# Two attentions and two feed-forwards on one core: first causal step by halves of queries, its maxima turned onto their own partitions

## The chip, the cores and the metric

The kernel runs on one core of a Trainium2 chip. The metric is the device time of one execution in microseconds; lower is better. The names are those of the profile: PE is TensorE, DVE VectorE, ACT ScalarE, POOL GpSimd and SP SyncE, whose queue issues most DMAs.

## The reference

The input x is 2 batches of 1024 tokens with 128 channels, f32. Four residual stages follow each other:

```python
x = x + _L0_attn_a_ref(_layernorm(x, axis=-1), L0_attn_a_W, L0_attn_a_b)
x = x + _L0_ffn_ref(_layernorm(x, axis=-1), L0_ffn_weight_q, L0_ffn_weight_scale, L0_ffn_bias)
x = x + _L0_attn_b_ref(_layernorm(x, axis=-1), ...)
x = x + _L0_ffn_ref(_layernorm(x, axis=-1), L0_ffn_weight_q, L0_ffn_weight_scale, L0_ffn_bias)
```

Attention a is causal, with 16 heads of 8 channels over 1024 tokens. The feed-forward quantises each row to int8 and multiplies it with an int8 weight of 128 x 128. Attention b has 16 heads of 64 channels; each token sees its own window of 128 tokens (causal) and 32 tokens of the whole sequence, picked by the largest scores of a scorer. The feed-forward after it has the same weights as the first.

## The kernel before

The work of each engine is one queue, written out ahead of time. A table of numbers gives every piece a time on one common scale, each engine's list is sorted by it, and semaphores hold the pieces together. The tables are `FIRST_F`, `PICKS_F`, `F_SECOND`, `B_PE` and its fellows; the functions `max_time`, `score_time` and `weigh_time` do the same for the causal steps. The numbers set the order only, not when anything runs.

**Causal steps.** A step is four heads of one batch, so there are eight (`STEPS_A`). Queries and keys lie in stacks `qst` and `kst` as three bf16 parts each, 72 rows, so that a product of bf16 matmuls is as exact as one in f32. A step first takes the row maxima: `maximum` on PE makes scores with the queries on the partitions, 22 units (`MAX_UNITS`) of 1 to 4 heads, in turn in two slots of two PSUM banks (`RING`), and DVE reduces each unit to `neg`. Units 0 to 5 hold queries 0 to 511, units 6 to 21 queries 512 to 1023. `split_maxima` splits `neg` into three bf16 parts, PE turns them (k == NM in `maximum`), `copy_rows` on DVE copies the turned rows to `nT`, and `load_rows` on SP brings them by DMA into rows 72 to 74 of `qst`, which meet rows of ones in `kst`. Then `score` makes scores with the keys on the partitions, 38 units in three banks, from which the maximum is already subtracted; `exponential` on ACT writes `probs`, POOL masks the diagonal blocks, `weigh` multiplies with the values in 12 groups, and `gather` turns the result back. The maxima of a step lie among the scores of the step before; for step 0 there is none before, and its maxima are mixed with the projections of batch 1 (`FIRST_AT`). `keep_busy` is filler: matmuls on constants whose result nobody reads. One stands ahead of each unit of maxima of step 0, six ahead of the turn of its rows and six ahead of its first score.

**Between the attentions.** Batch 0's feed-forward and scorer (`FIRST_F`) lie among the causal steps of batch 1; the choice of the 32 tokens (`PICKS_F`) and local step 0's projections lie in the last causal step.

**Local steps.** A local step is one window of 128 tokens, so there are sixteen. Their order on PE is `B_PE`: pg turns the picked probabilities, p0 to p3 turn the window's own by four heads each, s0 to s2 make the next step's scores, g and w0 to w3 weigh, q, k and v project ahead, and out is the output product. Turns and projections share banks 4 and 5 in alternation, so a turn waits until ACT has copied the bank used two turns earlier. The first scores of the local attention are entered `PROLOGUE_B` before the start of step 0.

## Time and profile before

| | us |
|---|---|
| time of the kernel before, median of 3 runs (lowest, highest) | 617.89 (616.46, 619.91) |
| the profiled execution, its own time | 614.38 |
| span of its instructions | 612.4 |
| busy in the span: PE, DVE, ACT, POOL | 561.5, 442.9, 406.0, 240.6 |
| mean granted TensorE clock (1 is full speed) | 0.973 |

The span runs from the first to the last instruction of the core. Times in rows count from its start. Busy time leaves waits out; a wait stands in brackets behind the instruction that it held up, with the instruction that ended it. A granted clock of 1.00 is 2.4 GHz, 0.50 is 1.2 GHz, and a number between means that the stretch has some of each.

### The profile page before, as it was taken

To read this page: it belongs to the slowest core of one execution; us is meant where nothing else is said; L and a number is where in the kernel's file an instruction comes from. 1 tells how busy PE (TensorE), PEld (TensorE's weight loads), DVE (VectorE), ACT (ScalarE), POOL (GpSimd) and SP (SyncE) were. 2 spreads that over 40 slices of the span, in tenths; PEclk is the share of its full clock that TensorE was granted. 3 is DMA by queue.
4 is the path that set the end of the run, shared out by engine and by line. 5 is a ranking of instruction groups with operands and counts; after the bars stand their busy time and mean duration, and the time that the engine had idled before them with its cause. 6 is when DMAs were issued, how large, how long until landed. Compare 5 with 4: busy or idle time off the path is not lost.

```text
span 612.4 us, 13347 instructions
## 1 busy us (share of the span) xinstructions
PE 561.5 (92%) x4840; PEld 349.3 (57%) x4840; DVE 442.9 (72%) x1263; ACT 406.0 (66%) x902; POOL 240.6 (39%) x470
## 2 busy tenths in 40 slices
PE   6898999999999898999988999999999999999973
PEld 2453434444444343423556777687778778777753
DVE  5777678788789988868477768469936667567565
ACT  4862567676667675798465677766567777677762
POOL 2253525132232443515021856874234353352422
PEclk8898699999999999999998999999999999999988
DMA  3340504154504140000000000000000000000000
GB/s 106 90 60 23 66 3 65 17 88 138 71 20 61 26 56 3 2 1 2 2 2 1 2 2 2 1 2 2 2 1 2 2 19 2 2 19 2 1 19 17
DMA packets 14565, 15.27 MB, mean 25 GB/s; under 512 B 2878, under 2 KB 10049, under 8 KB 14501
## 3 DMA queue, kind: packets, MB, share of 16 engines
q1 hardware_dynamic: 13951, 14.17, 12.4%
q8 instruction: 38, 0.62, 0.4%
q10 hardware_dynamic: 550, 0.26, 0.2%
q14 instruction: 26, 0.21, 0.1%
HBM read 3.67 MB, written 1.05 MB: 8 GB/s over the span
## 4 chain that ended last, share of the span: by engine, by line
PE 64%; DVE 18%; ACT 10%; issue 4%; POOL 3%; DMA 1%; POOLq 0%; DVEq 0%; ACTq 0%
PE PS L1652 9%; PE PS L1608 8%; PE PS L1631 7%; PE PS L1762 6%; DVE neg L953 5%; PE PS L1784 5%; PE PS L1799 4%; PE PS L1831 4%; PE PS L1758 4%; PE PS L1840 3%; PE PS L1822 2%; ACT pr L1471 2%; PE PS L1611 2%; ACT probs L1391 2%; DVE sums L1177 1%
## 5 line engine op out<-in xcount | busy, mean ns | idle before, releaser
L1391 ACT ACTIVATE probs<-PS 128x512 f32<-128x512 f32 (+1 forms) x304 | 156.7, 579 | 86.8 <-PE PS L1631 86.2
L953 DVE TENSOR_REDUCE neg<-PS 128x1 f32<-128x640 f32 (+7 forms) x176 | 174.1, 1025 | 39.0 <-PE PS L1611 38.1
L743 POOL TENSOR_SCALAR_AFFINE_SELECT probs<-probs 128x128 f32<-128x128 f32 (+2 forms) x176 | 60.2, 347 | 146.2 <-ACT probs L1391 141.1
L1471 ACT ACTIVATE pr<-pr,nmin 128x160 f32<-128x160 f32 x256 | 88.0, 419 | 25.7 <-DVE nmin L1165 25.7
L1608 PE MATMUL PS<-kst,qst 72*128 72x512 bf16 (+3 forms) x384 | 99.0, 336 | 6.5 <-DVE neg L953 4.8
L1631 PE MATMUL PS<-qst,kst 75*128 75x512 bf16 (+3 forms) x384 | 97.4, 334 | 3.0 <-ACT probs L1391 2.6
L1165 DVE CUSTOM_DVE_ANT_0 pr<-PS,masks 128x160 f32<-128x160 f32 x256 | 65.0, 319 | 24.9 <-PE PS L1784 24.6
L1652 PE MATMUL PS<-probs,va 128*9 128x512 f32 (+3 forms) x768 | 75.0, 492 | 2.9 <-ACT oT L1405 2.8
L1177 DVE TENSOR_REDUCE sums<-pr 128x6 f32<-128x960 f32 (+1 forms) x48 | 49.9, 1040 | 36.9 <-ACT pr L1471 36.1
L1608 PEld LDWEIGHTS PS<-kst,qst 72*128 72x128 bf16 x384 | 34.1, 100 | 52.3 <-DVE neg L953 25.1
L861 POOL TENSOR_TENSOR pr<-pr,inv 128x768 f32<-128x768 f32 (+1 forms) x42 | 56.5, 1344 | 0.0
L1631 PEld LDWEIGHTS PS<-qst,kst 75*128 75x128 bf16 x384 | 32.6, 100 | 39.2 <-ACT probs L1391 25.4
L860 POOL TENSOR_TENSOR prg<-pr,inv 128x192 f32<-128x192 f32 (+1 forms) x42 | 20.3, 482 | 87.3 <-DVE inv L1179 87.1
L1611 PE MATMUL PS<-causal,identb 128*128 128x128 bf16 x256 | 53.6, 224 | 0.0
L1784 PE MATMUL PS<-kT,qT 64*128 64x160 f32 x512 | 45.0, 317 | 0.7 <-DVE vg L1136 0.7
L1450 ACT ACTIVATE pT<-PS 128x512 f32<-128x512 f32 x64 | 36.1, 594 | 12.6 <-PE PS L1799 12.6
L1799 PE MATMUL PS<-ident,pr 128*128 128x128 f32 x256 | 38.0, 285 | 3.7 <-ACT pgT L1447 3.0
L1784 PEld LDWEIGHTS PS<-kT,qT 64*128 64x128 f32 x512 | 37.3, 193 | 6.5 <-issue 5.6
L1831 PE MATMUL PS<-pT,vw 128*64 128x128 f32 x512 | 38.2, 282 | 0.2 <-ACT pT L1450 0.2
L1762 PE MATMUL PS<-hT,wq 128*128 128x128 f32 x256 | 36.9, 287 | 0.3 <-ACT probs L1391 0.3
L1840 PEld LDWEIGHTS PS<-wo,boT 128*128 128x128 f32 x256 | 30.8, 192 | 10.1 <-issue 6.6
L1611 PEld LDWEIGHTS PS<-causal,identb 128*128 128x128 bf16 x256 | 25.4, 99 | 18.8 <-issue 2.4
(212 smaller groups left out, 849.9 us busy)
## 6 DMA issues: line engine op xcount, KB each, us to landing
qst<-parts SPq DMA_DIRECT2D x63, 64.0 KB
kst<-parts SPq DMA_DIRECT2D x63, 64.0 KB
out_dram<-xs SPq DMA_DIRECT2D x3, 256.0 KB, 2.2
qst<-partsr SPq DMA_DIRECT2D x6, 96.0 KB
kst<-partsr SPq DMA_DIRECT2D x6, 96.0 KB
xs<-in_L_attn_a_x_dram SPq DMA_DIRECT2D x2, 256.0 KB, 3.5
xs<-in_L_attn_a_x_dram SPq DMA_DIRECT2D x1, 512.0 KB, 6.1
wk<-in_L_attn_b_w_k_dram SPq DMA_DIRECT2D x1, 512.0 KB, 5.2
```

What stands on the lines that cost most here:

```text
L953: dve.tensor_reduce(neg[:, q % 2, h0:h0 + nh, t], src, X, ALU.max, negate=True).then_inc(max_drained, 1)
L1165: ins = dve.tensor_tensor_reduce(pr[par][:, h0 + h], PS[:, slot + h % 2, KEYS * (h // 2):KEYS * (h // 2 + 1)], masks[at[0]][:, at[1]], 1.0 ...
L1391: act.activation(probs[:, at % PROB_SLOTS, 0:nh * wide], PS[:, SCORE_BANK[q, u], 0:nh * wide], ACT.Exp).then_inc(exped, 1)
L1471: ins = act.activation(pr[par][:, h], pr[par][:, h], ACT.Exp, bias=nmin[:, par, h:h + 1], scale=-1.0)
L1608: mm = pe.matmul(PS[:, bank, at:at + ws], qst[i][0:ROWS, h, P * t:P * (t + 1)], kst[i][0:ROWS, h, s0:s0 + ws], start=True, stop=not last_p ...
L1611: mm = pe.matmul(PS[:, bank, at + ws - P:at + ws], identb[:], causal[:], start=False, stop=True)
L1631: mm = pe.matmul(PS[:, bank, n * wide:(n + 1) * wide], kst[i][0:MROWS, h0 + n, P * j:P * (j + 1)], qst[i][0:MROWS, h0 + n, lo_:lo_ + wide] ...
L1652: mm = pe.matmul(PS[32 * h:32 * h + VCOLS, 7, lo_ - BANK * c:BANK], va[:, q // GROUPS, q % GROUPS, j, h], probs[:, s, (h % per) * wide:(h ...
L1762: mm = pe.matmul(bank[:, P * r:P * (r + 1)], (wq if name[0] == "q" else wk)[:, c:c + P], h, start=True, stop=True)
L1784: mm = pe.matmul(PS[:, slot + half, KEYS * k:KEYS * (k + 1)], qT[rows, par, h0 // 2 + k], kT[rows, par, h0 // 2 + k], start=True, stop=True)
L1799: mm = pe.transpose(bank[:, P * r:P * (r + 1)], src, ident[:])
L1831: mm = pe.matmul(out_of(s, g, r), vw[:, s % 2, 4 * g + r], pT[:, 4 * g + r], start=False, stop=True, skip_group_check=True)
```

## The change

It has three parts, and all else stays.

1. **Causal step 0 by halves of queries.** After unit 5 of the maxima, those of queries 0 to 511 are split into parts (`nfirst`) by themselves, and after unit 21 the other half. Sixteen small turns per half (one for each head and tile) put the three parts of a row onto partitions 96 to 98 of a ring slot; `take_first_rows` on ACT copies them from there into rows 96 to 98 of `qst[0]`, two copies per half. No DMA is left in it for step 0, whose scores contract 99 rows instead of 75; POOL fills rows 64 to 95 of both stacks with zeros and rows 96 to 98 of `kst[0]` with ones at the start, and SP's DMAs of constant rows wait for the first two fills. The 11 score units and 4 weighing groups of queries 0 to 511 are entered before the other half's maxima are finished or right behind them. The projections of batch 1 are entered closer together, the quantised weight's cast, turn and copy go behind them. The second batch's statistics on DVE go among the first splits, its root and reciprocal behind the third unit of maxima. The filler stays ahead of the first six units and goes everywhere else. POOL makes the low parts of batch 1 later.
2. **Tables between the attentions.** Parts of `FIRST_F` from the turn of the quantised rows on are entered 0.8 to 9.6 earlier on the scale, `PICKS_F` 5.5 earlier, and the local attention's first scores and softmax 3.5 earlier. Some entries of `F_SECOND` move by a microsecond or two.
3. **Local steps.** On PE, s0 goes ahead of p1; ACT's and DVE's tables follow.

```diff
 def score_time(q, u):
+    if q == 0 and u < FIRST_SCORES:
+        return MAX_START + 13.0 + 0.6 * u
     return start_a(q) + STEP_A * SCORE_AT[u]
 def weigh_time(q, g):
+    if q == 0 and g < HALF:
+        return STEP_START - 7.0 + 2.0 * g
     return start_a(q) + STEP_A * WEIGH_AT[g]
-FIRST_AT = [("v", (0, 0), 2.0), ("v", (0, 1), 3.5), ("wq", 0, 5.0), ("hT", (1, 0), 5.6), ("hT", (1, 1), 6.6), ("q", (1, 0), 8.0),
-            ("q", (1, 1), 9.5), ("k", (1, 0), 11.0), ("k", (1, 1), 12.5), ("v", (1, 0), 14.0), ("v", (1, 1), 15.5)]
+FIRST_AT = [("v", (0, 0), 2.0), ("v", (0, 1), 3.5), ("hT", (1, 0), 4.7), ("hT", (1, 1), 5.6), ("q", (1, 0), 6.6),
+            ("q", (1, 1), 7.6), ("k", (1, 0), 8.6), ("k", (1, 1), 9.6), ("v", (1, 0), 10.6), ("v", (1, 1), 11.6), ("wq", 0, 12.4)]
-PROLOGUE_B = 14.0
+PROLOGUE_B = 17.5
-    items += [(start_a(STEPS_A - 1) + 1.0 + offset, "f", name, 0) for name, offset in PICKS_F[engine]]
+    items += [(start_a(STEPS_A - 1) - 4.5 + offset, "f", name, 0) for name, offset in PICKS_F[engine]]
-B_PE = [("pg", 0.0), ("p0", 0.45), ("p1", 0.95), ("s0", 1.5), ("s1", 2.5), ("g", 3.55), ("w0", 4.6), ("w1", 5.15), ("p2", 5.75),
+B_PE = [("pg", 0.0), ("p0", 0.45), ("s0", 0.95), ("p1", 1.6), ("s1", 2.5), ("g", 3.55), ("w0", 4.6), ("w1", 5.15), ("p2", 5.75),
-            load_rows(0)
+            pool.wait_ge(strip_made, 3)
+            for n, stack in enumerate((qst[0], kst[0])):
+                if n:
+                    pool.wait_ge(first_filled, n)
+                pool.memset(stack[64:FIRST_ROW].rearrange("p h s -> p (h s)").bitcast(F32), 0.0).then_inc(first_filled, 1)
+            pool.wait_ge(first_filled, 2)
+            pool.memset(kst[0][FIRST_ROW:FIRST_ROW + PARTS], 1.0).then_inc(first_filled, 1)
+            def take_first_rows(half):
+                r = RING["half", (0, half)]
+                act.wait_ge(first_turned_rows, half + 1)
+                for two in range(2):
+                    act.activation(qst[0][FIRST_ROW:FIRST_ROW + PARTS, 2 * two:2 * two + 2, BANK * half:BANK * (half + 1)],
+                                   PS[FIRST_ROW:FIRST_ROW + PARTS, 2 * (r % 2) + two, :].bitcast(BF16).rearrange("p (h s) -> p h s", h=2),
+                                   ACT.Copy).then_inc(first_rows, 1)
+            def first_rows_of(half):
+                r = RING["half", (0, half)]
+                turn_free(r)
+                pe.wait_ge(neg_chain, 4 * half + 4)
+                for h in range(QUAD):
+                    for t in range(HALF):
+                        mm = pe.transpose(PS[FIRST_ROW:FIRST_ROW + PARTS, 2 * (r % 2) + h // 2, 0:BANK].bitcast(BF16)[:, BANK * (h % 2) + P * t:BANK * (h % 2) + P * (t + 1)],
+                                          nfirst[:, half, :, h, t], identb[:])
+                mm.then_inc(first_turned_rows, 1)
-                if q == 0:
+                if q == 0 and k < FIRST_HALF:
                     keep_busy(1, 2 * s)
-                if (q, u) == (0, 0):
-                    keep_busy(6).then_inc(kept_busy, 1)
```

PE's queue around the first score, before the change. L1608 and L1611 are the maxima (here step 1's), L1526 is filler, L1631 is a score of step 0.

```order
L1608 MATMUL PS<-kst_106,qst_103 128x512
L1611 MATMUL PS<-causal,identb 128x128
L1526 MATMUL PS<-causal,identb 128x512 x6
L1631 MATMUL PS<-qst_102,kst_105 128x512
L1608 MATMUL PS<-kst_106,qst_103 128x512
L1611 MATMUL PS<-causal,identb 128x128
L1608 MATMUL PS<-kst_106,qst_103 128x512
L1611 MATMUL PS<-causal,identb 128x128
L1631 MATMUL PS<-qst_102,kst_105 128x512 x2
L1608 MATMUL PS<-kst_106,qst_103 128x512
```

PE's queue around the first score in the changed kernel: L1678 and L1681 are the maxima (here still step 0's), L1703 a score, L1927 the turn of the quantised weight.

```order
L1678 MATMUL PS<-kst_107,qst_104 128x512
L1678 MATMUL PS<-kst_107,qst_104 128x384
L1681 MATMUL PS<-causal,identb 128x128
L1927 MATMUL PS<-identb,wbf 128x128
L1703 MATMUL PS<-qst_104,kst_107 128x512
L1678 MATMUL PS<-kst_107,qst_104 128x512
L1678 MATMUL PS<-kst_107,qst_104 128x384
L1681 MATMUL PS<-causal,identb 128x128
L1703 MATMUL PS<-qst_104,kst_107 128x512 x2
L1678 MATMUL PS<-kst_107,qst_104 128x512
L1678 MATMUL PS<-kst_107,qst_104 128x384
L1681 MATMUL PS<-causal,identb 128x128
```

The first scores of step 0 now lie among its own last maxima, behind the turn of the weight, and the filler ahead of them is gone.

ACT's queue ahead of the first exponentials, before the change. L1361 and L1362 are the weight's cast and copy, L1313 the copies of batch 1's turned rows, L1317 to L1339 its projections, L1391 the exponentials.

```order
L1361 ACTIVATE wbf<-w_145 128x128
L1362 ACTIVATE wqT<-PS 128x128
L1313 ACTIVATE ahT<-PS 128x512 x2
L1317 ACTIVATE qk<-PS,bcol 128x512 x2
L1327 ACTIVATE parts_130<-qk 128x512 x2
L1322 ACTIVATE qk<-PS,bcol 128x512 x2
L1327 ACTIVATE parts_130<-qk 128x512 x2
L1332 ACTIVATE parts_130<-rest 128x512 x2
L1339 ACTIVATE va<-PS 128x4x4x8 x8
L1332 ACTIVATE parts_130<-rest 128x512 x2
L1391 ACT_TABLE_LOAD
L1391 ACTIVATE probs<-PS 128x512 x4
```

The same place of ACT in the changed kernel; L1362 is `take_first_rows`, L1448 the exponentials.

```order
L1362 ACTIVATE qst_104<-PS 3x2x512 x2
L1372 ACTIVATE qk<-PS,bcol 128x512 x2
L1382 ACTIVATE parts_132<-qk 128x512 x2
L1377 ACTIVATE qk<-PS,bcol 128x512 x2
L1382 ACTIVATE parts_132<-qk 128x512 x2
L1387 ACTIVATE parts_132<-rest 128x512 x2
L1394 ACTIVATE va<-PS 128x4x4x8 x8
L1387 ACTIVATE parts_132<-rest 128x512 x2
L1438 ACTIVATE wbf<-w_147 128x128
L1439 ACTIVATE wqT<-PS 128x128
L1448 ACT_TABLE_LOAD
L1448 ACTIVATE probs<-PS 128x512 x4
```

The two copies of maxima stand ahead of all projections of batch 1, and the weight's cast and copy behind them.

PE's queue in a local step, before. L1799 are turns, of the picked probabilities (prg) and of the window's own (pr); L1784 are the next step's scores.

```order
L1840 MATMUL PS<-wo,boT 128x128 x8
L1799 MATMUL PS<-ident,prg_113 128x128 x4
L1799 MATMUL PS<-ident,pr_111 128x128 x8
L1784 MATMUL PS<-kT,qT 128x160 x12
L1822 MATMUL PS<-pgT,vg_128 64x128 x16
L1831 MATMUL PS<-pT,vw 64x128 x8
L1799 MATMUL PS<-ident,pr_111 128x128 x8
```

The same place in the changed kernel (L1871 turns, L1856 scores).

```order
L1912 MATMUL PS<-wo,boT 128x128 x8
L1871 MATMUL PS<-ident,prg_115 128x128 x4
L1871 MATMUL PS<-ident,pr_113 128x128 x4
L1856 MATMUL PS<-kT,qT 128x160 x6
L1871 MATMUL PS<-ident,pr_113 128x128 x4
L1856 MATMUL PS<-kT,qT 128x160 x6
L1894 MATMUL PS<-pgT,vg_130 64x128 x16
L1903 MATMUL PS<-pT,vw 64x128 x8
L1871 MATMUL PS<-ident,pr_113 128x128 x8
```

Eight turns in one piece and twelve score matmuls in one piece have become pieces of four and six in alternation, the scores ahead of the second four turns.

## Rows read from the trace of the kernel before

**Rows 1.** Page part 5, the maxima: busy us, mean ns, idle before, releaser.

```profile
...
L953 DVE TENSOR_REDUCE neg<-PS 128x1 f32<-128x640 f32 (+7 forms) x176 | 174.1, 1025 | 39.0 <-PE PS L1611 38.1
...
```

**Rows 2.** Windows: busy us (instructions) of PE, PEld, DVE, ACT, POOL; granted clock; DMA.

```profile
...
50.00:60.00 10.00, 8.13 (x45) 3.76 (x46) 8.17 (x13) 0.13 (x1) 4.50 (x4) 0.86 0.08 24
60.00:70.00 10.00, 9.07 (x42) 4.64 (x41) 6.61 (x8) 6.06 (x12) 4.81 (x13) 0.67 0.54 70
70.00:80.00 10.00, 9.77 (x67) 3.36 (x65) 5.82 (x7) 5.69 (x12) 3.09 (x5) 0.79 0.35 42
290.00:350.00 60.00, 53.54 (x484) 37.91 (x483) 40.98 (x156) 34.58 (x81) 18.53 (x39) 0.97 0.01 2
...
420.00:500.00 80.00, 77.81 (x807) 62.48 (x804) 54.80 (x236) 54.90 (x133) 28.36 (x52) 1.00 0.01 2
...
```

**Rows 3.** Timeline of DVE, 20 to 62: start, us, instruction, [idle before, releaser].

```profile
...
22.61 0.64 DVE L936 TENSOR_SCALAR root_t<-mv 128x8 f32<-128x8 f32 x1
...
24.29 2.67 DVE L953 TENSOR_REDUCE neg<-PS 128x4 f32<-128x512 f32 x3
...
37.36 1.69 DVE L953 TENSOR_REDUCE neg<-PS 128x1 f32<-128x640 f32 x2 [0.64 <-PE PS L1611]
...
43.81 1.09 DVE L953 TENSOR_REDUCE neg<-PS 128x1 f32<-128x896 f32 x1 [0.27 <-PE PS L1611]
...
47.72 4.61 DVE L953 TENSOR_REDUCE neg<-PS 128x1 f32<-128x1024 f32 x4 [0.22 <-PE PS L1611]
...
54.03 3.65 DVE L953 TENSOR_REDUCE neg<-PS 128x4 f32<-128x512 f32 x4 [0.25 <-PE PS L1611]
...
```

**Rows 4.** Timeline of ACT, 20 to 62.

```profile
...
24.54 3.18 ACT L1307 ACTIVATE xn<-xs,first_shift,rstd 128x128 f32<-128x128 f32 x8
...
35.25 0.60 ACT L1313 ACTIVATE ahT<-PS 128x512 f32<-128x512 f32 x1 [0.94 <-PE PS L1534]
...
47.66 1.17 ACT L1332 ACTIVATE parts<-rest 128x512 bf16<-128x512 f32 x2
48.84 1.28 ACT L1391 ACT_TABLE_LOAD   x1
60.83 0.60 ACT L1391 ACTIVATE probs<-PS 128x512 f32<-128x512 f32 x1 [10.70 <-PE PS L1631]
...
```

**Rows 5.** Timeline of PE, 50 to 80.

```profile
...
57.66 2.76 PE L1526 MATMUL PS<-causal,identb 128*128 128x512 bf16 x6
...
68.86 1.06 PE L1631 MATMUL PS<-qst,kst 75*128 75x512 bf16 x2
...
71.03 1.90 PE L1652 MATMUL PS<-probs,va 128*9 128x512 f32 x8
...
75.75 1.48 PE L1652 MATMUL PS<-probs,va 128*9 128x384 f32 x24
...
```

**Rows 6.** Timeline of SP's DMA issues, 50 to 60.

```profile
...
53.81 2.61 SPq L647 DMA_DIRECT2D qst<-nT  x3
...
```

**Rows 7.** ACT by shape: nearest row to the copy of 3 x 1024.

```profile
...
L1408 ACT ACTIVATE xqT<-PS 128x1024 bf16<-128x1024 bf16 x2 | 2.0, 1020 | 0.8 <-PE PS L1674 0.8
...
```

**Rows 8.** Timeline of POOL, 2 to 24.

```profile
...
22.08 2.26 POOL L707 TENSOR_TENSOR rest<-qk,parts 128x512 f32<-128x512 f32 x2 [17.67 <-ACT parts L1327]
```

**Rows 9.** Timeline of PE, 300 to 335.

```profile
...
314.30 0.40 PE L1631 MATMUL PS<-qst,kst 75*128 75x128 bf16 x4 [1.24 <-ACT probs L1391]
...
325.00 0.66 PE L1799 MATMUL PS<-ident,prg 128*128 128x128 f32 x4 [2.00 <-DVE pr L1183]
...
326.97 3.49 PE L1784 MATMUL PS<-kT,qT 64*128 64x160 f32 x24
...
```

**Rows 10.** Timeline of DVE, 240 to 325.

```profile
...
243.22 0.47 DVE L1046 BATCH_NORM_STATS2 raw<-xs 128x6 f32<-128x128 f32 x2
...
322.99 0.82 DVE L1177 TENSOR_REDUCE sums<-pr 128x4 f32<-128x640 f32 x1 [2.25 <-ACT pr L1471]
...
```

**Rows 11.** PE's waits, 325 to 590: total us, times, longest.

```profile
...
PE PS L1799 <- ACT pgT L1447: 3.0, 12, 0.3
...
```

More of the change, by code:

```diff
@@ L26 @@
 MROWS = ROWS + PARTS
+FIRST_ROW = 96
 COPIES = PARTS * QUAD * HD_A
@@ L303 @@
         COUNT[_name, _at] = len(COUNT)
+        RING[_name, _at] = len(RING_KEYS)
+        RING_KEYS.append((_name, _at))
+    elif _name == "half":
         RING[_name, _at] = len(RING_KEYS)
@@ L708, in first_rest, with first_low @@
                                            ALU.subtract).then_inc(rest_made[i][side], 1)
-            def first_low(i):
-                for side in range(2):
+            def first_low(i, sides=range(2)):
+                for side in sides:
                     for k in range(2):
@@ L1382, in _ @@
                             first_values(i, k)
+                if i == 1:
+                    act.wait_ge(w64_in, 16)
+                    act.activation(wbf[:], w64[:, :, 0], ACT.Copy).then_inc(w_cast, 1)
+                    act.activation(wqT[:], ready(act, ("wq",))[:, 0:P // 2].bitcast(BF16), ACT.Copy).then_inc(taken_by(("wq",)), 1)
             def exponential(q, u):
@@ L1481, in _ @@
             for what, name, at in ACT_ORDER:
-                if what == "a":
+                if name == "half":
+                    take_first_rows(1)
+                elif what == "a":
                     (exponential if name == "exp" else copy_out)(*at)
@@ L1509, in turn_free @@
                         taken(pe, before)
+                    elif before[0] == "half":
+                        pe.wait_ge(first_rows, 2 * before[1][1] + 2)
                     else:
```

136 lines of the change are left out of this document (82 added, 54 removed), and 4 rows, old and new, of the table F_SECOND.

## The prediction

> **What bounds the kernel now.** I read the page first, then windows of ten microseconds, then the timeline of each engine where PE stops. After 90 us PE is busy nearly throughout: 77.81 of 80 us in the stretch of local steps [rows 2]. Two places are not like that. The first is the opening of the first causal step. DVE takes the maxima one unit after the other; its last four end at 52.33 [rows 3]. Until the maxima of all queries are known no score can be made, and ACT, done with the projections at 48.83 and with its table load at 50.12, sits idle for 10.70 us until the first score comes at 60.83 [rows 4]. Between lie the split into three parts, one turn, a DVE copy, three DMA issues that take 2.61 us [rows 6] and six filler matmuls that hold PE from 57.66 to 60.4 [rows 5]. TensorE's clock is part of the price: 0.67 and 0.79 granted from 60 to 80 us, that is 1.2 instead of 2.4 GHz for about half of that time, after PE had stood idle in parts between 50 and 64 [rows 2]. The second place is the pass from the causal to the local attention: from 290 to 350 PE is busy 53.54 of 60 us at a granted clock of 0.97, so 6.5 us idle and 60 x 0.03, about 1.6 us, to the clock [rows 2]. The largest waits are 2.00 us for the last softmax piece of local step 0 and 1.24 us for an exponential that stands behind the local ones on ACT [rows 9]; DVE itself waited 2.25 us for ACT's last exponentials [rows 10]. In the local steps one small wait comes back: PE for ACT's copy of the picked probabilities, 3.0 us in 12 times [rows 11].
>
> **The first causal step.** The work by units: a step's 22 reductions cost DVE 174.1 / 8 = 21.8 us [rows 1]; the first six (queries 0 to 511) cost about 6.1 of it, the other sixteen 15.7, of which the trace has the last four at 4.61 [rows 3].
>
> First half. The second batch's statistics go into gaps of DVE, so the maxima start at about 21.3 instead of 24.29. Its root and reciprocal (22.61 to 24.29, 1.7 us [rows 3]) now stand behind the third unit. So six units end at 21.3 + 6.1 + 1.7 + 0.4 of waits = 29.5, the split (0.9) at 30.4. ACT gets the second batch's shift 1.7 us later than before, and its 3.18 us of normalising with it [rows 4]; the quantised weight's cast and copy, which it did before the turns' copies, move behind the projections and give that back. So the copy that ended at 35.85 [rows 4] ends at about 35.2. PE's queue has the first query product ahead of the sixteen small turns, so these end at about 36.7, although the split was ready at 30.4. ACT's two copies of 3 x 1024 have no row; the floor is 0.60 each (512 elements, rows 4), the nearest row is 1.02 (1024 elements, [rows 7]), and I take 2 x 1.02: 39.0. Behind these copies ACT queues the second batch's queries and all that follows, and one slot of the two-slot ring is held until they end, so the tenth unit of maxima starts at 39.7, where it started at 37.36 [rows 3].
>
> Second half. ACT works through the projections without a gap, twelve copies of 512 columns at 0.57 (two took 1.17, [rows 4]) and the values at about 1.3: 39.0 + 8.1 = 47.1 (before: 48.83), then cast and copy of the weight, 48.2. PE's queue has the weight's turn, and DVE's the clearing of the output bank, ahead of the sixteenth unit: it starts at 48.7, before at 43.81 [rows 3]. The table load of 1.28 us [rows 4] lets the first exponential start at 49.5, eleven us earlier than now; eleven score units alternate on PE with the last six maxima. These wait a little for each other, and the maxima end at 56.8 instead of 52.33. A page of the Trainium skill speaks against the table load's price: "ScalarE: Activation LUTs", section "What ACT_TABLE_LOAD costs", adds a drain to the load, 2.66 us in all. Here the load starts 0.01 us after the instruction before it has ended and is followed by idle time, so the row can't exclude a drain behind it. By the Trainium skill's figure the exponentials and what waits for them come 1.4 us later, and the whole sum would be 6.5 us instead of 7.9.
>
> Then: split 57.6, sixteen turns 58.7, three groups of weighing 60.1, step 1's first unit on DVE at 60.75, before at 54.03 [rows 3]. It is 6.7 us late here. But the eleven score units that used to lie among step 1's first ten maxima are gone. Those ten cost DVE 3.65 for four [rows 3] and about 1.02 each for six [rows 1], 9.8 in all: the first score of the second half comes at 70.7. Before it came at 68.86 [rows 5]. Behind it the queue is unchanged but for four groups of weighing, 0.97 at full clock for the first (1.90 at half) and 1.41 for three, 2.4 us [rows 5], which are already done. From 68.86 to the end of step 1's maxima near 86.1 PE had 17.3 us, of which 5.4 at half clock (2.7 lost); without these and without the 2.4 it needs 12.2, and DVE's other twelve units need 21.8 - 9.8 = 12.0. Bound by both, with a few waits and part of the slow clock left, I put the point of 86.1 at 84.1: **gain 2.0**, with bounds of -3 (all of it at the slow clock) and +6 (below). Three POOL fills (32 x 2048 twice, 3 x 4096) are priced at nothing: POOL idles 17.67 us before 22.08 [rows 8]. SP's constant rows wait for two of them but are far ahead of the first parts.
>
> **The pass.** The unit exponentials of local step 0 are cut into threes among the causal ones, and the last four come in one piece ahead of ACT's query and key copies instead of behind them. DVE's 2.25 us wait [rows 10] and PE's 2.00 us behind it should go, and with that idle time the slow clock that followed it: 24 score matmuls took 3.49 us right after it [rows 9]. That is 2.0 + 1.6. Of the 1.24 us wait and the other small ones I count 0.4. **Gain 4.0**, bounds 1 and 6.4 (most of 6.5 + 1.6 gone, with the later waits kept). The feed-forward work between is moved 1.6 to 8 us forward. DVE is near its limit in that stretch; four pairs of statistics (0.47 + 0.25 each, [rows 10]) and small pieces now fall earlier into it. Bounds 0 and 2.8 lost; I take **0.5 lost**, as POOL and ACT pieces, not DVE's sum, changed there.
>
> **The local steps.** Twelve score matmuls are cut in two sixes, and the first six go ahead of the second turn. They need neither the bank that ACT frees nor what it copies, so the 0.25 us wait is covered in nearly each of the 12 cases [rows 11]. Bounds 0 and 3.0; **gain 2.4**, since the copy for the second quarter comes half a microsecond later but is wanted three later.
>
> **Sum.** 2.0 + 4.0 - 0.5 + 2.4 = 7.9 us. The profiled execution took 614.38 (its span is 612.4), 3.5 under the median of 617.89 of the runs shown. So 606.5 for an execution like it and **610.0** for the median.
>
> **Rivals.**
> 1. *The forecast*, 0.55, 606 to 613.
> 2. *The first step pays in full*, 0.15. If ACT reaches the projections' end early enough that neither the ring slot nor the weight's turn holds the maxima, they end at 52.3 as now; rows and turns take 2.9, ten units 9.8, so the second half's scores start at 65.0, 3.9 before now, with 2.4 less work and 2.7 less lost to the clock: 8 to 9 instead of 2. Total about 14, so 604. For it: DVE has 39.0 us of idle time over all maxima, nearly all for PE [rows 1]. Against: the single queue of ACT, counted above.
> 3. *The packing doesn't show*, 0.20. The waits of the pass only move to the next link (POOL, or causal exponentials behind local ones), and the first step breaks even; what is left is the local steps' 2.4: 615.5.
> 4. *The clock makes it slower*, 0.10. The change takes away sixteen fillers among the maxima and twelve at two stops, and puts four stops of PE (31 to 35, 45 to 47, 56 to 58, 61 on) where filler ran. In this trace half clock followed such stops [rows 2]. If 1.2 GHz holds from 48 on, scores, weighing and turns cost 4.8 more and the second half's scores start at 75.5; PE's 12.2 us behind them reach 87.7 at full clock, 1.6 later than now. Every further us at half clock costs 0.5. To be slower by 0.5% it must eat the other gains of 5.9 too, so it decides where half clock lasts past about 90 us: then 621 and more. The Trainium skill, "TensorE: Matmul & The Clock Gate", section "What's actually happening", has the same rule: "the default state is throttled, and activity releases the throttle." The trace agrees with it by its granted 0.67 and 0.79 after the stops [rows 2].
>
> **How the numbers follow.** The point is that of case 1. About 0.5%, 3.1 us, is what a measurement of this kernel can tell from no change. Faster by more than that: nearly all of 1 and 2, 0.69. Same: most of 3 and the edge of 1, 0.20. Slower: 4 and a little of 3, 0.11. The range, 602.5 to 617.5, leaves out case 4 and the far end of case 2; the forecast's own is 606 to 613.
>
> **What would show it.** First exponential at 49 to 50 us; DVE's last maxima of step 0 at 56 to 57.5, the tenth unit near 39.7, the sixteenth near 48.7; the second half's first score at 70 to 71; no wait of 2 us and no half clock between 315 and 330; PE's wait for the copy of picked probabilities under 0.7 in all. The prediction is wrong if maxima of step 0 end near 52, if the clock stays at half after 80, or if the pass still has over 4 us of idle PE.

## Result and profile after

The kernel became slower. After took 640.34 us (median of 4 runs, 636.85 to 647.41), before 618.88 us (median of 4, 616.46 to 619.91); the ratio is 1.0334, 95% interval 1.0275 to 1.0393. Forecast were 610.0 us and a range of 602.5 to 617.5. One of the four runs of after, 647.41, was in the slower state and is left out of the ratio. The profiled execution of after took 636.85 us (span 634.9), the one of before 614.38 (span 612.4): 22.5 us in the spans.

To see where they lie, the fastest way is one instruction that both kernels have at regular places. ACT copies each causal step's outputs in two halves (`oT`, sixteen in all), and each local step's (`boT`, sixteen). This table is worked out from the starts of these copies in the two profiled executions:

| copy | before | after | after is late by |
|---|---|---|---|
| causal step 0, first half | 78.56 | 69.62 | -8.9 |
| step 0, second half | 98.21 | 111.08 | 12.9 |
| step 1 first half, step 4 first half | 108.09, 194.22 | 120.69, 206.81 | 12.6, 12.6 |
| step 5, second half | 250.58 | 268.67 | 18.1 |
| step 6, second half | 282.29 | 299.93 | 17.6 |
| step 7, first half | 290.73 | 315.71 | 25.0 |
| step 7, second half | 321.25 | 348.15 | 26.9 |
| local step 0 | 336.60 | 359.85 | 23.2 |
| local step 15 | 600.35 | 622.79 | 22.4 |

So in these two executions the first causal step lost 12.6 us, the stretch from there to 315 us 12.4 more, the packed pass gave 1.7 back, and the local steps 0.8. Two of these numbers need care. Of the 12.4, 3.4 come between 207 and 243 us, ahead of the moved work: PE waits 1.82 us at 224.91 and half clock follows from 226.2 to 236.5. The kernel before has the same wait at 212.32, with full clock behind it in this execution. And nearly all of the local steps' 0.8 lies in the last interval between two copies (12.32 against 13.10), where before had half clock from 593.1 to 596.5; over the fourteen intervals ahead of it both kernels take 250.6.

The windows of after answer to [rows 2] (their columns: length, busy us of PE, PEld, DVE, ACT and POOL with instructions, granted clock, DMA):

```profile
50.00:60.00 10.00, 7.17 (x46) 3.25 (x48) 7.82 (x9) 9.23 (x23) 4.14 (x12) 1.00 0.55 68
60.00:70.00 10.00, 5.66 (x57) 3.31 (x50) 4.93 (x6) 2.30 (x3) 7.52 (x9) 0.66 0.48 60
70.00:80.00 10.00, 7.56 (x43) 3.04 (x41) 9.50 (x11) 0.22 (x1) 0.00 (x0) 0.80 0.00 0
80.00:90.00 10.00, 10.00 (x32) 4.26 (x30) 6.92 (x8) 5.54 (x10) 0.00 (x0) 0.50 0.01 2
...
290.00:350.00 60.00, 52.26 (x360) 28.62 (x353) 33.96 (x84) 33.27 (x73) 12.67 (x36) 0.89 0.01 2
420.00:500.00 80.00, 79.14 (x759) 61.55 (x760) 57.74 (x226) 51.41 (x123) 34.52 (x50) 1.00 0.01 2
```

The reader is to see three things. ACT is busy from 50 to 60, where it had stood idle: the early exponentials came. From 70 to 80 DVE is the busy engine (9.50 of 10) and ACT does nothing. From 80 to 90 PE is busy all the time at a granted clock of 0.50, 1.2 GHz (half clock lies from 62.4 to 69.2 and from 76.1 to 93.1); before had 1.00 there (9.86 us busy with 77 matmuls, now 32). Then DVE's timeline of after (start, us, instruction, idle time before it and who ended it), which answers to [rows 3]:

```profile
6.77 5.09 DVE L934 TENSOR_SCALAR xn<-xs,mv,rstd 128x128 f32<-128x128 f32 x4
...
26.22 2.79 DVE L993 TENSOR_REDUCE neg<-PS 128x4 f32<-128x512 f32 x3
...
42.77 0.82 DVE L993 TENSOR_REDUCE neg<-PS 128x1 f32<-128x640 f32 x1 [6.46 <-PE PS L1681]
...
53.18 0.48 DVE L1024 MEMSET PS<- 128x512 f32 x1 [1.54 <-ACT wqT L1439]
...
55.83 5.61 DVE L993 TENSOR_REDUCE neg<-PS 128x1 f32<-128x896 f32 x5 [0.23 <-PE PS L1681]
61.48 1.12 DVE L1005 CAST nfirst<-neg 128x16 bf16<-128x16 f32 x1
62.64 0.65 DVE L1007 TENSOR_TENSOR nrestf<-neg,nfirst 128x16 f32<-128x16 f32 x1
63.32 0.65 DVE L1009 CAST nfirst<-nrestf 128x16 bf16<-128x16 f32 x1
64.00 1.07 DVE L1011 TENSOR_TENSOR nfirst<-nrestf,nfirst 128x16 bf16<-128x16 f32 x1
70.11 2.77 DVE L993 TENSOR_REDUCE neg<-PS 128x4 f32<-128x512 f32 x3 [5.04 <-PE PS L1681]
```

Two groups are many times longer than they should be. Four normalisings at 6.77 take 5.09 us; the kernel before has the same four in 1.12. The second split of the maxima, from 61.48, takes 3.6 us; the first one (33.19 to 33.99, same shapes) took 0.17 or 0.18 each, 0.8 in all. POOL's timeline of after has what ran beside them:

```profile
4.46 1.80 POOL L728 MEMSET qst<- 32x2048 f32 x1
6.31 1.80 POOL L728 MEMSET kst<- 32x2048 f32 x1
8.17 3.54 POOL L730 MEMSET kst<- 3x4096 bf16 x1
...
60.30 2.27 POOL L749 TENSOR_TENSOR parts<-rest,parts 128x512 bf16<-128x512 f32 x2
62.53 1.40 POOL L762 TENSOR_TENSOR xs<-xs,bv 128x256 f32<-128x256 f32 x2
63.89 2.27 POOL L749 TENSOR_TENSOR parts<-rest,parts 128x512 bf16<-128x512 f32 x2
```

The last fill ends at 11.71, the normalisings at 11.86. Not everything on DVE was slowed: the four statistics beside the first fill (4.41 to 5.28) took 0.87 us as before. In the kernel before POOL's subtractions waited for the split to be done; the change took that wait away. ACT's timeline of after, beside [rows 4]:

```profile
42.33 1.93 ACT L1362 ACTIVATE qst<-PS 3x1024 bf16<-3x1024 bf16 x2 [3.26 <-PE PS L1643]
...
53.02 1.28 ACT L1448 ACT_TABLE_LOAD   x1
54.31 5.32 ACT L1448 ACTIVATE probs<-PS 128x512 f32<-128x512 f32 x11
67.12 1.93 ACT L1362 ACTIVATE qst<-PS 3x1024 bf16<-3x1024 bf16 x2 [7.49 <-PE PS L1643]
...
80.99 1.09 ACT L1448 ACTIVATE probs<-PS 128x512 f32<-128x512 f32 x2 [10.76 <-PE PS L1703]
```

Eleven exponentials start at 54.31, before 60.83. But behind them ACT stands 7.49 and 10.76 us. The gap of 10.70 us [rows 4] was not filled, it was moved behind eleven exponentials. PE's timeline of after, beside [rows 9]:

```profile
65.22 1.54 PE L1643 MATMUL PS<-identb,nfirst 128*3 128x128 bf16 x13 [4.34 <-DVE nfirst L1011]
...
307.05 0.38 PE L1784 MATMUL PS<-indexf,ones 1*128 1x32 f32 x2 [2.40 <-issue]
...
341.71 1.57 PE L1834 MATMUL PS<-hT,wq 128*128 128x128 f32 x8 [2.01 <-ACT probs L1448]
```

The wait of 4.34 us is the slow split. The one of 2.40 us is new: the product that spreads the picked tokens' indices over the partitions stands in PE's queue before DVE has found them (DVE writes the last index at 306.67). The 2.00 us wait of [rows 9] is gone from its place and stands, as 2.01, before a query product of the local attention, behind ACT's causal exponentials.

### The profile page after: what moved, and what is told of

It is laid out like the page before. It is cut to its first block, busy times and chain, and to the rows that moved or that the text cites. A ratio compares the mean times of both kernels' runs of the same rounds, so it can differ in the third digit from the quotient of the medians.

```text
span 634.9 us, 13360 instructions
## 1 busy us (share of the span) xinstructions
PE 576.1 (91%) x4843; PEld 355.1 (56%) x4843; DVE 451.2 (71%) x1266; ACT 409.6 (65%) x906; POOL 247.3 (39%) x473
## 4 chain that ended last, share of the span: by engine, by line
PE 65%; DVE 16%; ACT 11%; issue 4%; POOL 2%; DMA 1%; POOLq 0%; DVEq 0%; ACTq 0%
PE PS L1724 10%; PE PS L1703 8%; PE PS L1678 7%; PE PS L1834 7%; DVE neg L993 6%; PE PS L1856 6%; PE PS L1871 4%; PE PS L1903 4%; PE PS L1830 4%; PE PS L1912 3%; ACT pr L1528 2%; PE PS L1894 2%; PE PS L1681 2%; ACT probs L1448 1%; PE PS L1739 1%
## 5 line engine op out<-in xcount | busy, mean ns | idle before, releaser
L1448 ACT ACTIVATE probs<-PS 128x512 f32<-128x512 f32 (+1 forms) x304 | 157.2, 580 | 92.6 <-PE PS L1703 91.5
L1678 PE MATMUL PS<-kst,qst 72*128 72x512 bf16 (+3 forms) x384 | 102.3, 346 | 7.8 <-DVE neg L993 6.1
L1703 PE MATMUL PS<-qst,kst 75*128 75x512 bf16 (+7 forms) x384 | 101.3, 344 | 3.5 <-ACT probs L1448 3.2
L1724 PE MATMUL PS<-probs,va 128*9 128x512 f32 (+3 forms) x768 | 80.0, 519 | 2.3 <-ACT oT L1462 1.4
L1678 PEld LDWEIGHTS PS<-kst,qst 72*128 72x128 bf16 x384 | 34.3, 101 | 56.5 <-DVE neg L993 27.8
L1703 PEld LDWEIGHTS PS<-qst,kst 75*128 75x128 bf16 (+1 forms) x384 | 33.1, 101 | 40.2 <-ACT probs L1448 26.4
L1681 PE MATMUL PS<-causal,identb 128*128 128x128 bf16 x256 | 54.3, 226 | 0.0
L1856 PE MATMUL PS<-kT,qT 64*128 64x160 f32 x512 | 47.8, 315 | 0.8 <-DVE vw L1194 0.5
L1856 PEld LDWEIGHTS PS<-kT,qT 64*128 64x128 f32 x512 | 36.2, 186 | 10.2 <-issue 8.1
L1834 PE MATMUL PS<-hT,wq 128*128 128x128 f32 x256 | 38.9, 298 | 2.0 <-ACT probs L1448 2.0
L1871 PE MATMUL PS<-ident,pr 128*128 128x128 f32 x256 | 38.0, 280 | 1.2 <-ACT xqT L1465 0.7
L1834 PEld LDWEIGHTS PS<-hT,wq 128*128 128x128 f32 x256 | 33.3, 202 | 8.3 <-issue 5.9
L1681 PEld LDWEIGHTS PS<-causal,identb 128*128 128x128 bf16 x256 | 25.9, 101 | 20.2 <-issue 5.2
```

What stands on the lines that cost most here:

```text
L1448: act.activation(probs[:, at % PROB_SLOTS, 0:nh * wide], PS[:, SCORE_BANK[q, u], 0:nh * wide], ACT.Exp).then_inc(exped, 1)
L1678: mm = pe.matmul(PS[:, bank, at:at + ws], qst[i][0:ROWS, h, P * t:P * (t + 1)], kst[i][0:ROWS, h, s0:s0 + ws], start=True, stop=not last_p ...
L1681: mm = pe.matmul(PS[:, bank, at + ws - P:at + ws], identb[:], causal[:], start=False, stop=True)
L1703: mm = pe.matmul(PS[:, bank, n * wide:(n + 1) * wide], kst[i][0:rows, h0 + n, P * j:P * (j + 1)], qst[i][0:rows, h0 + n, lo_:lo_ + wide], ...
L1724: mm = pe.matmul(PS[32 * h:32 * h + VCOLS, 7, lo_ - BANK * c:BANK], va[:, q // GROUPS, q % GROUPS, j, h], probs[:, s, (h % per) * wide:(h ...
L1834: mm = pe.matmul(bank[:, P * r:P * (r + 1)], (wq if name[0] == "q" else wk)[:, c:c + P], h, start=True, stop=True)
```

## The experiments

Before and after differ in three parts that can be built one by one, so the first three kernels are the parts alone, and the fourth takes the two costs away that POOL's timeline suggests.

**Halves only.** In the changed kernel the feed-forward numbers (`FIRST_F`, `PICKS_F`, `F_SECOND`, `PROLOGUE_B`) and the local orders are put back.

> The first causal step by halves alone, with the order numbers of the feed-forward work, of the start of the local attention and of the local steps as before. Theory A (the loss lies mostly in the first causal step, 12.9 us by the trace when step 0's last output copy ends): about 630 us, ratio 1.020, and its trace shows the same 4.8 us delay until the first maxima, a second split of 3 to 4 us and half clock past 85 us. Theory B (the halves themselves break even, and the loss is made by their meeting with the moved feed-forward work): 616 to 621, ratio 0.995 to 1.003.

Measured: 633.19 us, ratio 1.0233 (1.0174 to 1.0292). Theory A. The copies are 16.3 us late from step 1 on and stay so to 307 us, half clock lasts to 97 us, and DVE's split takes 0.23, 1.07, 0.65 and 0.65 us.

**Orders only.**

```diff
-PROLOGUE_B = 14.0
+PROLOGUE_B = 17.5
-    items += [(start_a(STEPS_A - 1) + 1.0 + offset, "f", name, 0) for name, offset in PICKS_F[engine]]
+    items += [(start_a(STEPS_A - 1) - 4.5 + offset, "f", name, 0) for name, offset in PICKS_F[engine]]
```

and the tables `FIRST_F` and `F_SECOND` of the changed kernel, on the kernel before.

> Only the order numbers of the feed-forward work, of the indices of the picked tokens and of the start of the local attention, on the kernel before. Theory A (they carry a loss of their own: the trace of after has a wait of 2.40 us for the indices and half clock from 308 to 319 us behind it, and lags 14 us more at 350 us than at 200 us): 625 to 632 us. Theory B (the lag in that stretch is luck of the clock, which the first step's shift sets off): 615 to 620, with the wait of 2 us in front of the last softmax piece gone.

Measured: 625.07, ratio 1.0103 (1.0041 to 1.0165), at A's lower edge. Its copies are 1.8 us late up to 229 us, 8.1 at 270, 14.0 at 304.71 and 10.3 at local step 0. PE's timeline shows the places:

```profile
255.52 1.09 PE L1667 MATMUL PS<-ident,oT 128*128 128x128 f32 x8 [1.83 <-DVE neg L953]
...
296.46 0.38 PE L1712 MATMUL PS<-indexf,ones 1*128 1x32 f32 x2 [2.41 <-issue]
...
330.50 1.16 PE L1762 MATMUL PS<-hT,wq 128*128 128x128 f32 x8 [2.00 <-ACT probs L1391]
```

The first comes from DVE's queue: the shift of the second norm stands there 1.92 us for POOL's Newton steps (0.66 in the kernel before), with PE's maxima behind it:

```profile
254.42 0.31 DVE L1051 SCALAR_TENSOR_TENSOR shift<-mv,roots 128x8 f32<-128x8 f32 x2 [1.92 <-POOL roots L395]
```

Half clock followed from 257 to 267 and from 298 to 308.

**Local steps only.** `B_PE`, `B_ACT` and `B_DVE` of the changed kernel on the kernel before.

> Only the local steps' order (first six score matmuls ahead of the second turn) on the kernel before. Theory A: 616.5, that is 2.4 us faster, since PE's wait for the copy of the picked probabilities (3.0 us in all) goes; the traces of before and after, 4.4 us nearer at the end than at 350 us, allow up to 4. Theory B: the wait only moves to the next instruction, 618.9, no change.

Measured: 618.73 us, ratio 1.0002 (0.9971 to 1.0033). Theory B by the time, though not by its reason. PE's waits in its local steps no longer have the copy of the picked probabilities; instead one wait has grown from 0.4 us to this:

```profile
PE PS L1712 <- DVE indexf L1116: 2.0, 1, 2.0
```

And the wait that went was worth little. PE's timeline of one local step in the kernel before, then in this one:

```profile
508.56 0.60 PE L1799 MATMUL PS<-ident,pr 128*128 128x128 f32 x4
509.41 0.66 PE L1799 MATMUL PS<-ident,pr 128*128 128x128 f32 x4 [0.25 <-ACT pgT L1447]
510.00 1.90 PE L1784 MATMUL PS<-kT,qT 64*128 64x160 f32 x24
511.83 1.10 PE L1822 MATMUL PS<-pgT,vg 64*64 64x128 f32 x32
```

```profile
514.65 0.60 PE L1799 MATMUL PS<-ident,pr 128*128 128x128 f32 x4
515.18 1.09 PE L1784 MATMUL PS<-kT,qT 64*128 64x160 f32 x12
516.20 0.66 PE L1799 MATMUL PS<-ident,pr 128*128 128x128 f32 x4
516.78 1.09 PE L1784 MATMUL PS<-kT,qT 64*128 64x160 f32 x12
517.80 1.10 PE L1822 MATMUL PS<-pgT,vg 64*64 64x128 f32 x32
```

From the first of these rows to the last it is 3.27 us before and 3.15 now: two blocks of twelve scores take 1.02 + 1.02, one block of 24 took 1.83, so the cut costs 0.21, where the wait's end brought the second turn 0.32 closer. That is 0.12 us in this step. It would be 1.9 in sixteen steps like it, and the wait for the indices eats 1.6. But the steps are not all alike. By the `boT` copies, intervals of 16.62 us become 16.50, two of 17.62 become 17.92, one of 18.37 becomes 18.64, and the last one, 11.91 at full clock in the orders-only kernel, takes 12.32 in after, also at full clock.

The three parts alone lose 13.7, lose 5.6 and gain 0.8 us against the kernel before run beside them (619.49), 18.5 in sum; together they lose 21.5. So 3 us are not explained by the parts one by one.

**POOL's work out of DVE's way.** On the changed kernel:

```diff
+            pool.memset(kst[0][64:FIRST_ROW + PARTS].rearrange("p h s -> p (h s)").bitcast(F32), TWO_ONES).then_inc(first_filled, 1)
-            for n, stack in enumerate((qst[0], kst[0])):
...
+            dve.memset(qst[0][64:FIRST_ROW].rearrange("p h s -> p (h s)").bitcast(F32), 0.0).then_inc(first_filled, 1)
...
                 elif name == "low":
+                    pool.wait_ge(neg_chain, 8)
                     first_low(1, at)
```

(The keys' rows 75 to 95 hold ones instead of zeros; the queries' rows there are zero.)

> The changed kernel with two of its costs taken away: the fills (one POOL fill of 35 x 2048 instead of three that take 7.2 us, the other one on DVE before its input is there) and POOL's last subtractions and value biases kept behind the second split of the maxima. Theory A (DVE's 5.09 us for four normalisings and 3.5 us for the second split are POOL's doing, and part of the slow clock follows from the stop of PE behind the split): both go back to 1.1 and 0.9 us, first maxima at 21.5, split done by 57.5, and the time is 625 to 633 (the 4.8 and 2.6 us, and 0 to 8 us of half clock). Theory B (the operations of DVE are long for a reason of their own, such as operands or clock): they stay long, 638 to 641.

Measured: 633.50, ratio to before 1.0220 (1.0158 to 1.0282), that is 6.8 us less than after's 640.34 (7.5 by what each lost to the kernel before run beside it); half a microsecond over A's range, clearly not B. DVE's rows are back:

```profile
6.78 1.11 DVE L931 TENSOR_SCALAR xn<-xs,mv,rstd 128x128 f32<-128x128 f32 x4
...
62.98 0.18 DVE L1005 TENSOR_TENSOR nrestf<-neg,nfirst 128x16 f32<-128x16 f32 x1
```

But the split is done at 63.6 instead of 57.5, since PE, at half clock from 50 to 67 us, now paces the last maxima, and half clock is back from 74 to 91. By the copies this kernel is still 10.8 us late. The next kernels test that.

**Fillers.** On the kernel just described:

```diff
-                if q == 0 and k < FIRST_HALF:
+                if q == 0 or (q == 1 and k < 10):
                     keep_busy(1, 2 * s)
...
                 turn_free(r)
+                if half == 1:
+                    keep_busy(6, 2 * (r % 2))
                 pe.wait_ge(neg_chain, 4 * half + 4)
```

> The changed kernel with the fills and POOL's subtractions mended as in the run before it, and with filler matmuls put back: one ahead of each unit of maxima of step 0 and of step 1's first ten, and six ahead of the turns of the second half's maxima. Theory A (what is left of the first step's loss is the clock: half clock from 50 to 66 and from 74 to 90 us, where PE paces the maxima): most of it goes, the maxima of step 0 end near 57, the second half's first score comes at 69 to 71, and the time is 622 to 626. Theory B (the filler costs PE as much as the clock gives, or the clock stays at half with it): 632 to 636.

Measured: 626.19, ratio 1.0135 (1.0076 to 1.0194). Theory A within 0.2 us. It is 7.3 us less than without fillers; against the kernel before run beside each it lost 8.2 where that one lost 14.0, so 5.9. Between 42 and 212 us no stretch is at half clock. The copies are 1.4 us late instead of 10.8. The maxima of step 0 end at 60.1, though, not near 57, and the second half's first score is at 74.52:

```profile
52.75 3.81 ACT L1446 ACTIVATE probs<-PS 128x512 f32<-128x512 f32 x8
...
74.94 0.60 ACT L1446 ACTIVATE probs<-PS 128x512 f32<-128x512 f32 x1 [10.18 <-PE PS L1703]
```

**Indices later.** The orders-only kernel with `- 2.5` where the picks had `- 4.5`.

> The orders alone on the kernel before, but the work on the picked tokens' indices moved 3.5 us forward instead of 5.5. Theory A (the 2.41 us for which PE stands at the product that spreads the indices, and the ten microseconds of half clock behind it, come from this piece standing ahead of DVE's search): the wait goes, and 625.1 becomes 618 to 621. Theory B (half clock comes anyway, at another place): 623 to 626.

Measured: 620.87, ratio 1.0017 (0.9976 to 1.0058). Theory A. The wait before the spreading product is 0.71 us instead of 2.41, and no half clock follows it.

```profile
296.47 0.37 PE L1712 MATMUL PS<-indexf,ones 1*128 1x32 f32 x2 [0.71 <-issue]
```

**Pass and local steps, first feed-forward numbers as before.**

> The kernel before with the start of the local attention and the second batch's numbers as in the changed kernel, the picked tokens' work 3.5 us forward and the local steps' order; the first feed-forward numbers and the first causal step as before. Theory A (the packed pass gains the 3.8 us by which the orders-only kernel came nearer between 321 and 347 us, and the local steps lose nothing once the spreading of the indices waits longer): 615 to 616. Theory B (those 3.8 us were a part of what had been lost just ahead of them): 618 to 620.

Measured: 625.80, ratio 1.0136 (1.0094 to 1.0178). Both theories missed. With the first feed-forward numbers of before DVE's search ends 3.4 us later, counted from step 6's last copy, and the product moved forward finds a longer wait:

```profile
293.37 0.60 PE L1712 MATMUL PS<-indexf,ones 1*128 1x32 f32 x2 [4.09 <-issue]
```

Half clock runs from 292.6 to 306.3, and the copies go from 0.6 us late to 11.8, of which the pass gives 3.7 back. So the same move of the picks costs 1.2 us from step 6's last copy to step 7's first in the run just before and 5.6 here. The two differ in what stands in DVE's queue, and in the local orders.

**First feed-forward numbers only.** `FIRST_F` on the kernel before.

> The kernel before with the first feed-forward numbers alone. Theory A (DVE stands 1.92 us for POOL's Newton steps at the shift of the second norm, PE 1.83 us behind it, and 11 us of half clock follow; by the copies of the outputs 5.8 us): 624 to 625. Theory B (that was the picks' doing, and these numbers are harmless): 618 to 620.

Measured: 620.18, ratio 1.0042 (1.0007 to 1.0077): at B's edge, a loss of 0.1 to 0.8%. It does not settle A's reason. In its profile PE was already at half clock from 247 to 264 us, came late to the place of the wait and found DVE ready; the wait of 1.83 us is not there. Whether these numbers cost anything by it at full clock stays open.

**Scores earlier.** On the filler kernel, the scores and weighing of step 0's second half are taken up to 6 us earlier:

```diff
+def earlier(q, at):
+    return at - 0.2 * (1.0 - (at - 0.27) / 0.73) if q == 0 and at < 1.0 else at
```

> The kernel of the run with fillers, with the scores and the weighing of step 0's second half taken up earlier among step 1's maxima (6 us earlier at the first, in proportion less towards the step's end), so that they no longer stand behind ten of these. Theory A (what the halves still lack is that ACT's gap only moved: 10.18 us idle before the second half's first exponential): that exponential comes at 67 to 69 instead of 74.94, the end of step 0 up to 4 us sooner, and the time is 622 to 624. Theory B (DVE's reductions set the end of step 1's maxima, and the earlier scores only hold them up): 626 or slower.

Measured: 625.70, ratio 1.0116 (1.0074 to 1.0157), against 626.19 without: same. The second half's first exponential comes at 69.30, a little later than theory A says, and the time is 1.7 us above A's range and 0.3 under B's 626. ACT's gap shrinks from 10.18 to 5.93 us, and DVE's reductions of step 1 end at 86.4 instead of 87.1, though step 0's ended 1.4 sooner (58.75 against 60.14). So 4 us less of a gap on ACT bought nothing that the time shows; it is not the bound here.

**The kernel before, filled where PE waits.**

```diff
+STOPS = {(5, 6): 7, (6, 0): 3, (6, 5): 2, (6, 6): 3}
...
-                if q == 0:
+                if q == 0 or (q == 1 and k < 10):
                     keep_busy(1, 2 * s)
+                if (q, k) in STOPS:
+                    keep_busy(STOPS[q, k], 2 * s)
```

> The kernel before with filler matmuls where PE waits: one ahead of each of step 1's first ten units, seven ahead of the unit for which it waits 1.82 us near 212, three, three and two ahead of three units of the next step. Theory A (the clock falls after such waits, in some runs at 64 to 74 us and in others at 206 to 222 and 246 to 262; by the copies of the outputs a stretch costs 3 to 8 us): with all of them filled 612 to 614. Theory B (filler only takes time from PE, or the clock falls nonetheless): 618 to 621.

Measured: 615.02, ratio 0.9930 (0.9895 to 0.9965). A microsecond above A's range, 0.7% faster than the kernel before. The granted clock is 1.00 in both places where it falls in other runs:

```profile
60.00:80.00 20.00, 19.15 (x136) 8.58 (x134) 15.89 (x18) 12.13 (x24) 8.81 (x18) 1.00 0.47 68
200.00:264.00 64.00, 57.21 (x463) 25.48 (x464) 55.58 (x105) 43.52 (x91) 26.85 (x78) 1.00 0.14 21
```

I had placed some fillers wrongly: seven ran at 178.8 us and three at 203.4, where PE had no wait. By the copies the fillers in steps 5 and 6 cost 2.5 us.

**Halves with everything mended**, and the orders of the kernel before, with the same fillers.

> The halves of queries with everything mended (fills, POOL's subtractions, fillers, earlier scores), fillers at the same waits as the filled kernel before, and the feed-forward, pass and local orders of the kernel before. Theory A (by step 0's last copy the halves with fillers are 7.2 us behind the kernel before where its clock stays full, and earlier scores give 3 to 4 of that back): 3 to 4 us slower than the filled kernel before, 616 to 618. Theory B (the halves gain as forecast once they are not disturbed): 2 us faster than the filled kernel before, 610 to 612.

Measured: 620.21, ratio 0.9998 (0.9968 to 1.0029), 5.2 us slower than the filled kernel before. This is theory A's side, two microseconds above its range; 3.8 of the 5.2 are there at step 0's last copy (100.33 against 96.51). DVE's last maxima of step 1 end at 84.36 in the filled kernel before and at 88.18 here, the same 3.8. Their last rows, of the filled kernel and of this one:

```profile
82.00 2.36 DVE L954 TENSOR_REDUCE neg<-PS 128x1 f32<-128x1024 f32 x2 [0.36 <-PE PS L1614]
```

```profile
85.82 2.36 DVE L996 TENSOR_REDUCE neg<-PS 128x1 f32<-128x1024 f32 x2 [0.58 <-PE PS L1688]
```

How much of the 3.8 is the halves' own, these two profiles can't say. Half clock lay at 34.0 to 40.8 and 51.0 to 54.4 in this kernel and only at 35.9 to 39.4 in the filled one. And one opening does not always take the same time: in the six unfilled kernels that have the first causal step of the kernel before, step 1's maxima end anywhere from 80.22 to 87.86 us and step 0's last copy comes from 92.37 to 100.00 (86.06 and 98.21 in the profile of before). A lateness of a few microseconds in the first step, counted against the one profile of before, carries this spread. The 5.2 us between the medians of two kernels run side by side does not.

**Filled, and the local steps.** The kernel before with one filler ahead of each of step 1's first ten units, seven ahead of unit (6, 5) alone, the local orders of the change, and the spreading product of the second batch 1.5 us later (`"sp": (6, 5.0)`).

> The filled kernel before with its fillers kept only where they lay in idle time (one ahead of each of step 1's first ten units, seven ahead of the unit before the one for which PE waits 1.82 us; the others had cost 2.5 us by the copies of the outputs), with the local steps' order of the changed kernel and the spreading of the indices 1.5 us later. Theory A: 615.0 less 2.5 for the fillers, less 0.12 us in each of 16 local steps (the turn and the two halves of scores take 3.15 instead of 3.27 us), 611 to 613. Theory B (the clock falls again where fillers are gone, or the local steps give nothing): 615 to 619.

Measured: 611.14, ratio 0.9898 (0.9863 to 0.9932). Theory A, and the fastest kernel of this study, 1.0% faster than before and 4.6% faster than after (611.14 / 640.34, not measured side by side). How the gain over the filled kernel's 615.02 divides is known only in part. At step 7's last copy this profile is 4.2 us ahead of the filled one's (317.84 against 322.05), 1.7 of it from the opening, where the two programs are alike, and 2.5 from the fillers left out. Its sixteen local steps take 262.72 us from the first `boT` copy to the last, against 263.76 in before, which has half clock in the last interval, and 263.33 in the filled kernel, which does not: the new order is worth 0.6 us there, not 1.9.

## Why the prediction was wrong

**The POOL fills, priced at nothing.** This is the first step that failed. The prediction looked whether POOL was free ("POOL idles 17.67 us before 22.08") and not whether DVE was. The fills ran beside DVE's normalisings, which took 5.09 us instead of 1.12. The maxima began at 26.22 where 21.3 was forecast, 4.9 us late, and the last maxima ended 4.6 late, at 61.4 against 56.8. With the fills mended the maxima began at 23.74, 23.48, 22.10 and 21.96 (four kernels), so the fills cost 2.5 to 4.3 us of this, and the forecast's start was 0.7 to 2.4 too early besides. The last maxima gained less: 60.1 with the fillers. The Trainium skill has a rule that bears on it. "SBUF — State Buffer", section "SBUF: two separate sides", says that DVE (in a mode that uses two ports) and GpSimd share one pair of ports under a lock held for a whole instruction, and that the other blocks meanwhile. The trace agrees in that the normalisings end 0.15 us behind the last fill; in which mode they ran, no run shows.

**The second split at 0.9 us.** It took 3.6. The prediction did not count POOL's subtractions among the things moved, although the diff takes away the wait that had kept them behind the split. With the wait back the rows show 0.8. These two are shown by rows of DVE with and without the work beside them; the experiment took both away in one kernel, so their shares in its 6.8 us are only read from the rows.

**The clock at 0.10.** The rival "the clock makes it slower" named the mechanism and its deciding point, half clock lasting past about 90 us: it lasted to 93.1. It did not hold from 48 on, as the rival's sum had it, but lay from 62.4 to 69.2 and from 76.1 to 93.1. I gave it one chance in ten, arguing from the few stops of before. Fillers alone gave 5.9 to 7.3 us back, and with the two above the first step's loss went from 12.6 to 1.4 us by the copies, against one profile of before with slow clock in that place. The rival had expected the clock to follow four stops. In the trace it also followed a stretch from 69.2 to 76.1 us in which PE was busy 4.74 of 6.90 us between DVE's reductions, and from 80 to 90 it stayed low while PE was busy all the time. The Trainium skill, "TensorE: Matmul & The Clock Gate", section "What's actually happening", says that activity releases the throttle; the trace agrees with it by the return at 93.1, after a stretch of full load, and by the fillers.

**"Gain 2.0" in the first causal step.** Even mended the step doesn't gain: 620.21 against 615.02 for a filled kernel before, with 3.8 us of this by step 0's last copy. The sum counted 2.7 us for slow clock that would go; in the local-only kernel, which is the kernel before up to there, that slow clock isn't there at all (below): the 2.7 belonged to one execution of before, not to the program. And nothing pays for the forecast's own path, maxima of step 0 four to five microseconds later with step 1's ten units behind them: DVE's reductions of step 1 set the end, and they start when step 0's have ended. Early exponentials do not help there. What held the maxima up was as forecast: the tenth unit waited for ACT's row copies (42.77, DVE idle 6.46), and these took 0.97 each where 1.02 was taken.

**"0.5 lost" in the tables.** The bounds were 0 to 2.8; the trace of after lost 12.4 us between 207 and 316 us (3.4 of it with the half clock behind the wait at 224.91, which before has too), and the orders alone made the kernel 1.0% slower, the pass's gain included. The sum had priced DVE's small pieces. It had not asked, of each moved instruction that waits, whether what it waits for moved as far. The spreading product did not wait for room but for DVE's search: 2.40 us, and ten microseconds of half clock. The wait by itself is shown by the run that moved the picks less: 0.71 us and no half clock behind it. Its share of the median is not, as that kernel's profile lost time to half clock elsewhere (206 to 223 and 247 to 264).

**"Gain 4.0" in the pass.** From step 7's second copy to local step 0's it was 3.7 us shorter (15.35 before, 11.70 after), but 1.9 of that had been lost just ahead of it, so 1.7 in after and up to 3.7 in the orders alone. The reason given was wrong: the 2 us wait did not go, it moved (2.01 us at 341.71), and half clock followed it there too, from 342 to 346. Rival 3 had named this link, causal exponentials behind local ones.

**"Gain 2.4" in the local steps.** The wait went as forecast, from 3.0 us to 0.2. The term was mis-sized: what the cut in two costs PE (0.21 us each time) wasn't priced, and no next wait was looked for. Where both orders ran at full clock it measured 0.6 us (262.72 against 263.33); alone, with the longer wait for the indices, it gave nothing.

**The table load** was taken at 1.28 us against the 2.66 of "ScalarE: Activation LUTs" in the Trainium skill, section "What ACT_TABLE_LOAD costs". In after the first exponential starts 0.01 us behind the load's end (53.02 + 1.28, 54.31) with work waiting. No drain is to be seen behind it, and the measurement decides for 1.28.

## What the runs showed of the hardware

The kernel before does not have one time. In 64 executions beside the experiments it took from 612.8 us at a mean granted clock of 0.982 to 622.8 us at 0.960, and between these time and clock go together (correlation -0.85, 3.9 us for 0.01 of clock). What follows a wait differs from one execution to the next. PE's 1.82 us wait at 212 us in the profile of before was followed by full clock; at the same wait at the same unit in the local-only kernel the clock fell to half, from 207.5 to 224.6, which made its copies 6.2 us later, while that kernel ran at full clock from 64 to 74, where before had half. The wait, of before and of the local-only kernel:

```profile
212.32 0.45 PE L1608 MATMUL PS<-kst,qst 72*128 72x512 bf16 x2 [1.82 <-DVE neg L953]
```

```profile
208.34 0.71 PE L1608 MATMUL PS<-kst,qst 72*128 72x512 bf16 x2 [1.82 <-DVE neg L953]
```

Here are the two windows of the local-only kernel, to be held against those of the filled kernel above:

```profile
60.00:80.00 20.00, 18.68 (x133) 7.68 (x131) 15.04 (x17) 13.27 (x27) 7.81 (x17) 0.98 0.46 59
200.00:264.00 64.00, 58.61 (x391) 26.06 (x388) 48.74 (x93) 37.27 (x75) 24.74 (x69) 0.81 0.14 20
```

The halves-only and orders-only kernels had full clock behind this wait, as before had; after and the kernels with the picks less early, with the pass and local orders, and with the first numbers alone had 10 to 17 us of half. So a single profile says what a stop may cost, not what it does cost on the mean. What decides between the two I can't show.

Small DVE operations are not safe from POOL: on 128x16 elements they took up to 1.12 us beside POOL's subtractions and 0.17 without.

## What to carry to other kernels

An idle engine is free only if the work put on it doesn't hold up another: look at what DVE does at that moment before POOL gets anything, and count a wait that the diff removes as work moved. Of a wait in PE's queue price three things: its length, the clock behind it, and where it goes when it is removed; filler ahead of known waits paid here (0.7% with some of it misplaced, 1.0% with that removed and the local order changed), and filler where PE had no wait cost 2.5 us. Before a term for slow clock is booked as a gain, look whether a second execution of the same program has it at all. Starting consumers early does nothing where the next step's producer sets the end: ask which engine's last instruction the next step waits for, and whether the change makes that one earlier.
